# A graph network kernel: a node's shift looked up with matmuls instead of an indirect DMA, and another interleaving of fetches and sends

### What does this kernel compute?

```python
def spline_conv(x, row, col, basis, idx, W, b):
    z = jnp.einsum('ni,kio->nko', x, W).reshape(N * K, Fout)
    gathered = z[col[:, None] * K + idx]
    msg = jnp.einsum('es,eso->eo', basis, gathered)
    out = jax.ops.segment_sum(msg, row, num_segments=N)
    ...
    return out / jnp.maximum(deg, 1.0)[:, None] + b

row, col = (edge_index[0], edge_index[1])            # src, dst
basis, idx = spline_basis(pseudo)
h = jnp.ones((N, 1), x.dtype)
h = elu(spline_conv(h, row, col, basis, idx, stn1_w, stn1_b))   # first convolution
h = elu(spline_conv(h, row, col, basis, idx, stn2_w, stn2_b))   # second
h = elu(h @ stn3_w + stn3_b)
t = h @ stn4_w + stn4_b                                         # (N, 3): a shift for every node
new_pseudo = jnp.clip(pseudo + t[col] - t[row], 0.0, 1.0)
basis2, idx2 = spline_basis(new_pseudo)
return spline_conv(x, row, col, basis2, idx2, conv_w, conv_b)   # third
```

### What does the change do?

In the third convolution the own shift of a group is no longer fetched by GpSimd. The relative places of the groups (`node_in`) are turned and stored behind the rows of destinations, one more row of 128 values for each chunk; the row comes into SBUF with a small broadcast DMA beside the destinations, and the compare that makes the one-hot matrix of the destinations also makes that of the groups (17 x 128 columns instead of 16 x 128). ScalarE copies the shifts of the chunk's two blocks, split into three BF16 parts, into a small tile, and TensorE multiplies the one-hot matrix with them (six matmuls of 3 columns) at the head of the first gather of a chunk. In the first convolution the numbers of the runs are copied by VectorE, as soon as the runs before have landed, and not by GpSimd; and the sends go four at a time behind each pair's fetch, in place of eight behind every second pair. Their number, 208, stays.

```diff
-FIRST_W, LATE_W = 8, 8
-FIRST_STEPS = 26
+FIRST_W, LATE_W = 4, 8
+FIRST_STEPS = 52
...
-        g.dst_rows = nc.dram_tensor("dst_rows", (NTS, P), F16).ap()
-        g.t_rows = nc.dram_tensor("t_rows", (NBLK * P, 4), F32).ap()
+        g.dst_rows = nc.dram_tensor("dst_rows", (NTS + NCK, P), F16).ap()
...
+        g.t_ranked = sb("t_ranked_parts", [P, NBLK, 3, 3], BF16)
...
@@ first_conv @@
                 def fetch(m):
                     pool.wait_ge(s_taken, m + 1)
-                    pool.tensor_copy(run_idx[:, :], g.edge_run[:, :, ds(m, 1)].rearrange("p s o -> p (s o)")
-                                     ).then_inc(s_run_idx, 1)
                     pool.wait_ge(s_run_idx, m + 1)
...
                 with pool.Fori(0, FIRST_STEPS // 2) as i:
                     for r in range(2):
-                        for n in range(2):
-                            fetch(i * 4 + (ALONE + 2 * r + n))
+                        fetch(i * 2 + (ALONE + r))
                         pool.wait_ge(s_send_in[r], i * 32 + 32)
...
-                def take(m):
+                def next_runs(m):
+                    dve.tensor_copy(run_idx[:, :], g.edge_run[:, :, ds(m, 1)].rearrange("p s o -> p (s o)")
+                                    ).then_inc(s_run_idx, 1)
+
+                def take(m, follows=True):
                     dve.wait_ge(s_run, m * 32 + 32)
+                    if follows:
+                        next_runs(m + 1)
...
@@ the turned rows behind the first convolution @@
-                for m in range(NTR):
-                    n = min(P, NTS - m * P)
+                for m, (of_slots, c0, n, row) in enumerate(turns):
                     if m >= 2:
                         pe.wait_ge(s_turn16, m - 1)
-                    pe.transpose(pd[0:n, m % 2, 0:P], low[:, m * P:m * P + n], g.ident[:, :]).then_inc(s_turn, 1)
+                    columns = low if of_slots else g.node_in
+                    pe.transpose(pd[0:n, m % 2, 0:P], columns[:, c0:c0 + n], g.ident[:, :]).then_inc(s_turn, 1)
...
@@ shift_network @@
-                sp.dma_start(g.t_rows.rearrange("(p b) w -> p b w", p=P), t[:, :, :]).then_inc(s_put, 16)
...
+                split_parts(dve, st, [g.t_ranked[:, :, k, :] for k in range(3)], t[:, :, 0:3],
+                            rest[:, :, :, :].rearrange("p b d h -> p (b d h)").rearrange("p (n d) -> p n d", d=3))
...
@@ third_conv @@
-    rows = sb("dst_rows_in", [P, 2, CH * P], F16)
-    hot_lo = sb("dst_hot", [P, 2, 2, CH * P], BF16)
+    rows = sb("dst_rows_in", [P, 2, ROWS_W], F16)
+    hot_lo = sb("dst_hot", [P, 2, 2, ROWS_W], BF16)
...
+                sp.dma_start(rows[:, half, CH * P:ROWS_W],
+                             g.dst_rows[ds(k + NTS, 1), :].to_broadcast([P, P])).then_inc(s_row[half], 16)
...
             def four_chunks(i, extra):
-                for half in range(2):
-                    pool.wait_ge(s_own[half], i * 32 + 16)
-                pool.tensor_copy(own_idx[:, :], g.group_n[:, ds(i * DEEP, DEEP)]).then_inc(s_own_idx, 1)
-                pool.wait_ge(s_own_idx, i + 1)
                 for n in range(DEEP):
-                    k = i * DEEP + n
-                    pool.wait_ge(s_own[n % 2], i * 32 + (n // 2 * 16 + 16))
-                    pool.wait_ge(s_wide, k + 1)
-                    pool.sem_inc(s_tick, 1)
-                    pool.indirect_dma_start(own[:, n % 2, :], None, g.t_rows,
-                                            bass.IndirectOffsetOnAxis(own_idx[:, n:n + 1], 0)).then_inc(s_own[n % 2], 16)
                     if extra:
...
-            def own_shifts(k, half, loads):
-                dve.wait_ge(s_own[half], loads * 16 + 16)
+            def own_shifts(k):
+                dve.wait_ge(s_got, k * ROUNDS + (1 + 2 * ROUNDS))
                 dve.wait_ge(s_spread, k + 1)
...
+            def bring_shifts(k, half):
+                (block,) = load_values(nc, ACTE, g.base[0:1, ds(k, 1)], NBLK - 2)
+                act.wait_ge(s_got, k * ROUNDS + 1)
+                act.activation(t_win[:, half, :],
+                               g.t_ranked[:, :, :, :].rearrange("p b k d -> p (b k d)")[:, ds(block * 9, 18)],
+                               ACT.Copy).then_inc(s_win, 1)
...
+                    if rnd == 2 and left >= 4:
+                        bring_shifts(k + 4, half)
...
                 pe.wait_ge(s_chosen, k * ROUNDS + (rnd + 1))
+                if rnd == 2:
+                    pe.wait_ge(s_wide, k + 3)
                 pe.sem_inc(s_pe_turn, 1)
+                if rnd == 0:
+                    pe.wait_ge(s_win, k + 1)
+                    for n in range(6):
+                        pe.matmul(own, hot_lo[:, half, n // 3, CH * P:ROWS_W],
+                                  t_win[:, half, n * 3:(n + 1) * 3], start=(n == 0), stop=(n == 5))
```

More of the change, by code:

```diff
@@ L255, in program @@
         g.node_in = sb("node_in_chunk", [P, NCK])
-        g.group_n = sb("group_n", [P, NCK], U32)
         g.base = sb("base_block", [1, NCK], I32)
@@ L885, in group_tables @@
     of_odd, rank_f = sb("of_odd_chunk", [P, 2, 2, NPAIRS]), sb("rank_f", [P, 2, NPAIRS])
-    node, node_i = sb("node_of_group", [P, NCK]), sb("block_and_row_of_group", [P, 2, NCK], I32)
+    node = sb("node_of_group", [P, NCK])
     base_f = sb("base_node", [1, NCK])
@@ L964, in _ @@
             st.do(dve.tensor_copy(node[:, :], ptr[:, 0, 0:NCK]))
-            st.add(dve.tensor_copy(node_i[:, 0, :], node[:, :]))
             st.do(dve.tensor_copy(g.base[:, :], node[0:1, :]))
[L967 to L970, removed]
             st.do(dve.tensor_scalar(g.base[:, :], g.base[:, :], 7, None, ALU.logical_shift_right))
@@ L1116, in first_conv @@
     LOOP = NCK // 2
-    assert ALONE + 2 * FIRST_STEPS == NPAIRS
+    assert ALONE + FIRST_STEPS == NPAIRS and FIRST_STEPS % 2 == 0
     def all_chunks(eng, chunk):
         for half in range(2):
-            chunk(0, half, half, 2)
-        with eng.Fori(0, LOOP - 3) as i:
+            chunk(0, half, half, 3)
+        with eng.Fori(0, LOOP - 4) as i:
             for half in range(2):
-                chunk(i + 1, half, 2, 2)
-        for left in (1, 0):
+                chunk(i + 1, half, 2, 3)
+        for left in (2, 1, 0):
             for half in range(2):
@@ L1264, in chunk @@
                     if left >= 2 and half == 0:
-                        take(i + 2)
+                        take(i + 2, left >= 3)
                     if made >= 2:
@@ L1268, in chunk @@
                     node_hot(k, half)
+                next_runs(0)
                 take(0)
@@ L1375, in first_conv @@
     loop_bufs.close()
-    NTR = -(-NTS // P)
+    turns = ([(True, c0, min(P, NTS - c0), c0) for c0 in range(0, NTS, P)]
+             + [(False, c0, min(P, NCK - c0), NTS + c0) for c0 in range(0, NCK, P)])
     dst_i, part_i, low = sb("slot_dst", [P, NTS], I32), sb("slot_dst_part", [P, NTS], I32), sb("slot_dst_low", [P, NTS])
@@ L1456, in _ @@
             def _(sp):
-                for m in range(NTR):
-                    n = min(P, NTS - m * P)
+                for m, (of_slots, c0, n, row) in enumerate(turns):
                     sp.wait_ge(s_turn16, m + 1)
-                    sp.dma_start(g.dst_rows[m * P:m * P + n, :], rows16[0:n, m % 4, :]).then_inc(s_out_rows[m % 4], 16)
+                    sp.dma_start(g.dst_rows[row:row + n, :], rows16[0:n, m % 4, :]).then_inc(s_out_rows[m % 4], 16)
                 for m in range(4):
-                    sp.wait_ge(s_out_rows[m], -(-(NTR - m) // 4) * 16)
+                    sp.wait_ge(s_out_rows[m], -(-(len(turns) - m) // 4) * 16)
 def second_conv(g, c, w_dram):
@@ L1831, in shift_network @@
     s_dve, s_min, s_exp, s_elu, s_t = sem("s_dve_h"), sem("s_min3"), sem("s_exp3"), sem("s_elu3"), sem("s_t")
-    s_ht, s_put = sem("s_ht_rows"), sem("s_ht_put")
+    s_ht = sem("s_ht_rows")
     with ExitStack() as c1:
@@ L1844, in _ @@
                 sp.dma_start(b4[:, :], stn4_b.rearrange("(o f) -> o f", o=1).to_broadcast([P, 3])).then_inc(s_w, 16)
-                sp.wait_ge(s_ht, 1)
-                sp.dma_start(g.t_rows.rearrange("(p b) w -> p b w", p=P), t[:, :, :]).then_inc(s_put, 16)
                 sp.wait_ge(s_turned, USED_BLK * 16)
@@ L1849, in _ @@
                              g.t_by_node.rearrange("(p b) w -> p b w", p=P)[:, 0:USED_BLK, :]).then_inc(s_by_node, 16)
-                sp.wait_ge(s_put, 16)
             @block.gpsimd
@@ L1946, in third_conv @@
     hot = sb("node_hot", [P, 2 * P])
-    own_idx = sb("own_idx", [P, DEEP], U32)
-    own, own_wide, own_pos = sb("own_shift", [P, 2, 4]), sb("own_wide", [P, CH, 3]), sb("own_pos", [P, CH, 3])
+    t_win = sb("t_of_two_blocks", [P, 2, 2 * 9], BF16)
+    own_wide, own_pos = sb("own_wide", [P, CH, 3]), sb("own_pos", [P, CH, 3])
     in_tile, of_group = sb("in_tile", [P, CH]), sb("of_group", [P, P])
-    rows = sb("dst_rows_in", [P, 2, CH * P], F16)
-    hot_lo = sb("dst_hot", [P, 2, 2, CH * P], BF16)
+    ROWS_W = (CH + 1) * P
+    rows = sb("dst_rows_in", [P, 2, ROWS_W], F16)
```

(36 more changed lines are left out.)

### What did one profiled run look like?

The page is one execution under the profiler, slowest core; times in us unless marked ns, Lnnn a source line. Parts: engine busy times, 40 slices in busy tenths (PEclk is TensorE's granted clock), DMA queues, the critical chain, the costliest instruction groups (busy, mean ns, idle before and its releaser), DMA issues. The chain is left out here.

```text
span 9874.4 us, 383826 instructions
## 1 busy us (share of the span) xinstructions
PE 7239.1 (73%) x145173; PEld 6389.9 (65%) x145174; DVE 7328.7 (74%) x18033; ACT 4472.1 (45%) x10180; POOL 5861.4 (59%) x6094
## 2 busy tenths in 40 slices
PE   5465555555465339999999936999999768888888
PEld 4365555555354238888888825777777647777776
DVE  7698888888555437777777725888877659999887
ACT  0011111111244225555555513444444369999996
POOL 0277777777566677777777667777777711111111
PEclk9999999999999999999999958999999969999887
DMA  1232233343200134444444302222222135555554
GB/s 47 17 85 77 74 74 76 75 76 75 37 8 8 29 115 142 148 139 139 142 147 148 113 6 57 65 63 64 63 63 64 44 105 141 143 142 141 139 138 97
DMA packets 834993, 870.27 MB, mean 88 GB/s; under 512 B 613091, under 2 KB 617767, under 8 KB 834400
## 3 DMA queue, kind: packets, MB, share of 16 engines
q1 hardware_dynamic: 601408, 521.57, 19.6%
q0 software_dynamic: 233504, 347.63, 14.7%
HBM read 625.77 MB, written 135.05 MB: 77 GB/s over the span
## 5 line engine op out<-in xcount | busy, mean ns | idle before, releaser
L860 POOL DMA_INDIRECT edges_by_rank<-rank_stage,rank_idx x1568 | 1581.0, 1008 | 504.5 <-issue 468.9
L1570 POOL DMA_INDIRECT c_near_ranked<-h_rows,c_idx x1568 | 1482.9, 946 | 486.3 <-issue 455.4
L1694 ACT ACTIVATE c_products<-c_pa 125x512 f32<-125x512 f32 x2304 | 1189.8, 602 | 1101.6 <-PE c_pa L1738 1064.2
L2042 POOL DMA_INDIRECT edges_b<-c_send_rows,c_send_idx x1152 | 1285.5, 1116 | 351.1 <-issue 325.8
L2571 POOL DMA_DIRECT2D rows<-local_rows x548 | 303.7, 554 | 1554.5 <-DVE hot_d L2589 1431.3
L1749 PE MATMUL c_py<-c_products,c_weights 125*64 125x128 f32 x18432 | 1161.3, 280 | 0.0
L330 PE MATMUL acc_s<-hot_col,hot_row 128*123 128x91 f16 x3136 | 423.0, 313 | 969.9 <-ACT start_table L817 769.3
L2198 ACT ACTIVATE c_products<-c_pa 125x1024 f32<-125x1024 f32 x576 | 590.2, 1025 | 1068.5 <-PE c_pa L2281 1065.2
L1749 PEld LDWEIGHTS c_py<-c_products,c_weights 125*64 125x64 f32 x18432 | 1020.9, 139 | 55.0 <-issue 0.2
L330 PEld LDWEIGHTS acc_s<-hot_col,hot_row 128*123 128x123 f16 x3136 | 363.4, 221 | 1026.2 <-issue 731.8
L841 PE MATMUL pg_s<-start_table,hot_turned 123*128 123x91 f32 x3136 | 1006.2, 460 | 0.0
(11 more groups left out here) (445 smaller groups left out, 18475.3 us busy)
## 6 DMA issues: line engine op xcount, KB each, us to landing
rows<-local_rows POOLq DMA_DIRECT2D x548, 256.0 KB, 4.1
own_d<-hparts SPq DMA_DIRECT2D x2192, 48.0 KB, 3.0
hi_rows_in<-hi_rows SPq DMA_DIRECT2D x392, 256.0 KB
near_by_rank<-c_near_ranked SPq DMA_DIRECT2D x98, 768.0 KB
c_dst_rows_in<-dst_rows SPq DMA_DIRECT2D x144, 512.0 KB
rows_both<-hi_rows SPq DMA_DIRECT2D x196, 196.0 KB
near_h<-c_near_h SPq DMA_DIRECT2D x72, 512.0 KB
c_near<-near_h SPq DMA_DIRECT2D x144, 256.0 KB
```

The lines of the kernel that those rows point to most:

```text
L860: pool.indirect_dma_start(g.ranked, bass.IndirectOffsetOnAxis(idx[:, r, q:q + 1], 0), stage[:, r, q, :], None).then_inc(s_sent[r], 16)
L1570: pool.indirect_dma_start(near[:, b, q, :], None, g.h1_rows[0:USED_BLK * P, :], bass.IndirectOffsetOnAxis(idx[:, b, q:q + 1], 0)).then_inc ...
L1694: last = act.activation(by_round[:, half, r, rnd], pa[0:K3, r, 0:TR * P].rearrange("p (f e) -> p f e", f=width), ACT.Copy)
L2042: pool.indirect_dma_start(g.edges_b, bass.IndirectOffsetOnAxis(sending.idx[:, n, q:q + 1], 0), sending.rows[:, n, q, :], None).then_inc(se ...
```

### What were the times without the change?

| | |
|---|---|
| time, median of 3 runs | 9883.25 us (9881.35 to 9886.13) |
| profiled execution, its own time | 9876.11 us |
| span of the profile | 9874.4 us |
| PE busy | 7239.1 us (73%) |
| DVE busy | 7328.7 us (74%) |
| ACT busy | 4472.1 us (45%) |
| POOL busy | 5861.4 us (59%) |
| edge-run fetches of the first convolution | 144, from 2602.4 to 3316.9 us |
| own-shift fetches of the third convolution | 144, from 5920.0 to 7829.2 us |

### What was expected?

POOL's queue of indirect DMAs was taken to bound both convolutions, with PE binding the third after the change. 9883 - 125 (first) - 145 (third) = 9613 us; predicted 9610 us, range 9540 to 9690.

### What happened to the run time?

New time over old: 0.9642, so faster.

The changed kernel takes 9532.49 us (median of 4 runs, 9523.74 to 9535.04); the kernel before took 9884.69 us beside it. The ratio is 0.9642, with a 95% interval of 0.9625 to 0.9658. That is 352 us less, where 270 us were forecast and 9540 us was the lower end of the range.

The account below looks back on a forecast made before the run.

Parts of the forecast that it names:

- 145 us for the third convolution: Third convolution: 108 us from 144 chunks at 0.75 us less each, plus about 40 us kept from the start; together 145 us.
- 125 us for the first: First convolution: 52 x 2.2 + 16 x 0.9 us, about 125 us, from a shorter POOL queue for each pair.
- TensorE's time for a chunk: Third convolution: PE binds after the change, busy 11.9 us a chunk before; with the lookup, 12.05 us a chunk taken.
- The lookup was put at 0.25 us: Third convolution: the lookup adds six short matmuls a chunk at about 0.04 us each.
- That TensorE would then set the pace: Third convolution: without own-shift DMA and index copy POOL needs 11.2 us a chunk, and then PE binds.
- The period before: Third convolution, kernel before: 313 sends in 500 us are 39.1 chunks, 12.8 us each, with POOL's queue setting the pace.
- What the start of the stage gains: Third convolution, first four chunks: 54 extra sends, 75 us, hold up nobody after the change; about 40 us is kept.
- a pair was put at 8.2 us: First convolution: every pair gets the 9.1 us pattern, less about 1 us for POOL's copy with its wait: 8.2 us.
- The 9.1 us measured in the first phase: First convolution, 2640 to 2760 us: seven POOL instructions a pair, 92 in 120 us, so 9.1 us a pair.
- the four DMAs behind each fetch of the first phase: First convolution, 2640 to 2760 us: described as four sends that POOL puts behind each pair's fetch.
- The rival that TensorE and ScalarE would wait for each other at the lookup: Third convolution: period grows to 14.6 us, 260 us less the 125, about 10020 us; held unlikely, slower given 0.02.
- The table stores and the two more turned blocks: Removed table stores and two more turned blocks: claimed to change a few microseconds.

### Why was the prediction right in kind and too small in size?

What was forecast of the cause holds. In both stages the queue of indirect DMAs on GpSimd set the pace, and the change made it shorter. The main cause of the measured 352 us is in the third convolution: an indirect DMA (0.98 us and 0.3 us before it) and a quarter of an index copy were taken off a queue of nine DMAs a chunk, and the period of a chunk fell from 12.88 to 11.63 us, where TensorE and no longer GpSimd sets it. That stage alone gave 207 us of the 352. It is shown by a kernel that kept the fetch of the shifts and made one send of rows fewer in each chunk (those rows are not written): 192 us less, a period of 11.61 us; with one more send left out only 3 us more. With the change of the third convolution alone the kernel took 9684.5 us, 197 us less. So it is not the way in which the shift is looked up that counts, but the slot in GpSimd's queue. The wait of VectorE for the fetch, 1.9 us a chunk and 0.6 with the one send fewer, was a sign of the full queue and no latency of its own.

The forecast was 9610 us, from 145 us for the third convolution and 125 us for the first; 207 and 149 were measured, 86 us more in all by the traces.

TensorE's time for a chunk was put at 11.9 us of present work, plus 0.25 for the lookup, less 0.1: 12.05 us. **This step failed, and it is 60 us of the 86 missing (144 x 0.42).** The measured period is 11.63 us. The 11.9 us was TensorE's busy time while it was starved, taken as its work. TensorE's three large groups, 6500 to 7000 us, first in the kernel before and then in the one with seven of the eight sends, which runs the same matmuls, without the lookup and without a gap (count, then busy us and mean ns):

```profile
L2281 PE MATMUL c_pa<-c_near_apart,c_basis 32*125 32x128 f32 x5036 | 185.0, 284 | 0.0
L2260 PE MATMUL c_pt<-t_parts,c_dst_hot 128*128 128x78 bf16 x3768 | 160.5, 199 | 2.1 <-DVE c_t_chosen L2098 2.1
L2294 PE MATMUL c_py<-c_products,c_weights 125*32 125x128 f32 x2512 | 102.5, 281 | 0.0
```

```profile
L2281 PE MATMUL c_pa<-c_near_apart,c_basis 32*125 32x128 f32 x5540 | 200.0, 280 | 0.0
L2260 PE MATMUL c_pt<-t_parts,c_dst_hot 128*128 128x78 bf16 x4152 | 175.6, 199 | 0.0
L2294 PE MATMUL c_py<-c_products,c_weights 125*32 125x128 f32 x2768 | 111.5, 279 | 0.0
```

A chunk has 96 matmuls of L2260. Before, TensorE was busy 466.49 us of these 500, which is 466.49 / (3768 / 96) = 11.89 us a chunk, and 500 / (4152 / 96) = 11.56 us when it was full. By the busy time of one matmul of each group (36.7 against 36.1 ns, 42.6 against 42.3, 40.8 against 40.3; 128, 96 and 64 of them a chunk) the slow stretches that follow TensorE's waits come to about 0.15 us a chunk. The other 0.17 us is overlap: the busy times of all its groups add up to more than the engine's, by 0.98 us a chunk before and by 1.14 us when it was full. The lookup was put at 0.25 us and took 0.17.

The 11.56 us could be read from the trace before, from the distances of starts where TensorE's groups run back to back:

```profile
6616.89 1.02 PE L2260 MATMUL c_pt<-t_parts,c_dst_hot 128*128 128x78 bf16 x24
6617.84 1.15 PE L2281 MATMUL c_pa<-c_near_apart,c_basis 32*125 32x128 f32 x32
6618.92 0.63 PE L2310 MATMUL c_small<-c_group_out,c_node_hot 128*128 128x32 f32 x4
6619.48 0.64 PE L2294 MATMUL c_py<-c_products,c_weights 125*32 125x128 f32 x16
6620.06 1.01 PE L2260 MATMUL c_pt<-t_parts,c_dst_hot 128*128 128x78 bf16 x24
```

The first, second and fourth of these lines stand for 0.95, 1.08 and 0.58 us, four times a chunk: 10.44 us. The third is 0.56 us, and two more small groups (L2269, L2303) are 0.33 us each, with 0.10 us less for the gather before L2269. The sum is 11.56 us.

The rest, point by point:

- That TensorE would then set the pace: right. It is busy 500 of 500 us in the changed kernel; a kernel with the lookup made four times, so with 18 more small matmuls a chunk, had a stage 63 us longer, all of their 0.45 us a chunk.
- The Trainium skill, "Trainium Kernel Development and Optimization", section "Performance Expectations", says that matmul busy time is a bad measure of how near a kernel is to its roofline, because matmuls are pipelined. The trace agrees: in the kernel before, 93% busy, 2.7% of the busy time (11.89 against 11.56 us a chunk) was no work, beside the 7% of visible gaps.
- The period before was put at 12.8 us, from a window of 500 us; over the whole loop it was 12.88. That is another 12 us. What the start of the stage gains, where 54 extra sends are in GpSimd's queue, was put at 40 us and was 28, which takes 12 us off again: up to the first fold of a group's outputs the stage took 6017.2 - 5935.5 = 81.7 us before and 5840.1 - 5786.5 = 53.6 us after.
- First convolution, where GpSimd fetches runs of edges for each pair of chunks, mechanism right: a GpSimd wait of 3.0 us for VectorE's take in every turn of two pairs, and a copy with its wait of about 1 us a pair. Alone, four sends behind each fetch gave 63 us, and the run numbers copied by VectorE 52 us, in the whole run.
- Its size: a pair was put at 8.2 us and takes 7.7. The 9.1 us measured in the first phase of that stage, less 1 us, was right for that phase (120 / (89 / 6) = 8.1 us, of which the waits and longer fetches of that phase are part), but was carried over to the loop, where six DMAs at about 1.0 us and 0.3 us before each are the whole pair. Counted from the instructions instead of the window, 6 x 1.3 = 7.8 us, the term would have been right; it is 24 us. The forecast also called the four DMAs behind each fetch of the first phase sends of edges. They are writes of `node_of_place`, and the sends begin only behind them; as they take as long (1.04 us on average), this did no harm.
- The rival that TensorE and ScalarE would wait for each other at the lookup did not come: no wait for it stands in the changed kernel, and TensorE has no gap.
- The table stores and the two more turned blocks: as forecast, next to nothing; from the last run fetch to the first gather of the third convolution 2618.6 us before and 2619.1 after.

### What carries over to other kernels?

When an engine is full with equal pieces of work, count pieces: a piece less on the queue that binds is worth its whole price, until the next engine binds, and the cheapest test is to leave one piece out, whichever it is, and then a second. Here the two bounds lie close together: after the change GpSimd's sends take 11.3 us a chunk and TensorE 11.7, so by an estimate from these two a cut of more than 0.4 us in TensorE's work would let GpSimd set the pace again; no run tried it. The next bound must not be read from the busy time of an engine that is still being starved: take its work from groups that run back to back, and sum those. Where one buffer makes a queue wait for a consumer, spread the queue's other work between two uses of the buffer before adding a second buffer.

### What did the runs show of the hardware?

TensorE's clock fell after its waits in the kernel before. Its timeline there:

```profile
6606.65 1.00 PE L2260 MATMUL c_pt<-t_parts,c_dst_hot 128*128 128x78 bf16 x24 [0.66 <-DVE c_t_chosen L2098]
6608.94 0.63 PE L2269 MATMUL c_small<-c_own_wide,c_of_group 128*128 128x48 f32 x2 [1.29 <-issue]
6609.51 2.09 PE L2281 MATMUL c_pa<-c_near_apart,c_basis 32*125 32x128 f32 x32
```

and the windows inside and before that stretch:

```profile
6609.00:6614.00 5.00, 5.00 (x73) 4.26 (x74) 4.80 (x9) 1.29 (x2) 4.08 (x4) 0.50 0.39 106
6600.00:6605.00 5.00, 5.00 (x132) 4.38 (x128) 2.69 (x5) 2.92 (x9) 3.49 (x5) 1.00 0.23 57
```

After two waits of 0.66 and 1.29 us the granted clock is 0.50 (1.2 GHz), and 32 products take 2.09 us; at 1.00 (2.4 GHz) they take 1.15. TensorE is full in both windows, but gets 73 matmuls done in one and 132 in the other. Without waits, in the changed kernel, the clock is 1.00 throughout 6500 to 7000 us.

The same column can't be trusted everywhere. It stands at 1.00 in the first 3000 us of the kernel before and at 0.50 in the changed one, and the matmuls there take the same time. The window 1000 to 1500 us, first of the kernel before, then of the changed one:

```profile
1000.00:1500.00 500.00, 286.85 (x1884) 280.43 (x1885) 407.24 (x850) 67.33 (x237) 384.13 (x381) 1.00 0.33 75
```

```profile
1000.00:1500.00 500.00, 290.06 (x1905) 283.61 (x1904) 410.44 (x854) 66.42 (x235) 384.00 (x381) 0.50 0.34 75
```

Both are 0.15 us busy a matmul. The durations decide; no cause of the different column was looked for.

A matmul of 3 columns is not free: 0.62 us for 24 are 26 ns each. The Trainium skill, "TensorE: Matmul & The Clock Gate", section "Wait — 56ns, not 53.3ns?", says that the distance between the starts of two matmuls never falls below about 25 ns however few columns they have; the trace agrees.

GpSimd's instructions grow beside some of VectorE's: a copy of two values a lane took 0.81 us in place of 0.18 when it fell beside a VectorE operation with two SBUF inputs. The fetch of own shifts took 1.36 us on average in place of 0.98 when each chunk had one send fewer, and 1.00 us when it had two fewer, though the chunks were as dense. What differs is what VectorE does beside it. With one send fewer, and then with two fewer:

```profile
6612.33 0.69 DVE L2143 TENSOR_TENSOR c_near_apart<-c_near,c_real 128x512 f32<-128x512 f32 x1
6612.38 1.49 POOL L2034 DMA_INDIRECT c_own_shift<-t_rows,c_own_idx  x1 [0.30 <-issue]
```

```profile
6607.54 1.45 DVE L2105 TENSOR_REDUCE c_t_of_dst<-c_t_chosen 128x48 f32<-128x1248 f32 x1
6608.04 0.98 POOL L2034 DMA_INDIRECT c_own_shift<-t_rows,c_own_idx  x1 [0.30 <-issue]
```

With one send fewer 32 of the 43 fetches from 6500 to 7000 us began beside that product of two SBUF inputs, and each took 1.48 to 1.50 us; the other 11 took 0.98 to 1.00. In the kernel before (40 fetches) and with two sends fewer (43) none began beside it, and the longest took 1.00 and 1.34 us. So the length of a queue that is counted in instructions depends on where they fall. That the same contention is the cause fits these counts, but no run tested it.
